# A decoder layer: cross-attention scores with 64-row products for the rest of q, both heads issued first

## The edit

`scores_b` now issues both heads' scores in one call, at the start of the unit, with all q_high products first (each head still waits for the exponential that frees its banks). The q_low products use only the 64 rows `OWN[h]` that hold anything, head 0 on rows 0 to 63 and head 1 on rows 64 to 127, in turn. The zeros in the other half of `q_low` are no longer written, and the count that TensorE waits for is lowered to match.

```diff
-            def scores_b(pg, k, it, h, u=None):
-
-                if h == 0 and u is not None:
-                    pe.wait_ge(a_expb, u * 2 + 1)
-                if it == 0 and h == 0:
+            def scores_b(pg, k, it, u=None):
+
+                if it == 0:
                     pe.wait_ge(v_pj, pg * V_PJ + V_PJ)
                     pe.wait_ge(g_pj, pg * G_PJ + G_PJ)
+                tile = slice(it * P, (it + 1) * P)
+                for h in range(2):
+                    if u is not None:
+                        pe.wait_ge(a_expb, u * 2 + h + 1)
+                    for c in range(2):
+                        pe.matmul(bank[:, 2 * h + c, 0:KH], q_high[k][:, h, tile], k_split[k][:, h, c * KH:(c + 1) * KH],
+                                  start=True, stop=False)
                 for c in range(2):
-                    for q in (q_high, q_low):
-                        last = pe.matmul(bank[:, 2 * h + c, 0:KH], q[k][:, h, it * P:(it + 1) * P],
-                                         k_split[k][:, h, c * KH:(c + 1) * KH], start=(q is q_high), stop=(q is q_low))
-                last.then_inc(pe_sb, 1)
+                    for h in range(2):
+                        last = pe.matmul(bank[:, 2 * h + c, 0:KH], q_low[k][OWN[h], h, tile],
+                                         k_split[k][OWN[h], h, c * KH:(c + 1) * KH], start=False, stop=True)
+                        if c == 1:
+                            last.then_inc(pe_sb, 1)
...
-                def next_scores(h):
-                    if it < T - 1:
-                        scores_b(pg, k, it + 1, h, u)
-                    elif slot != NB * NU - 1:
-                        scores_b(pg + 1, 1 - k, 0, h, u)
-
-                next_scores(0)
+                if it < T - 1:
+                    scores_b(pg, k, it + 1, u)
+                elif slot != NB * NU - 1:
+                    scores_b(pg + 1, 1 - k, 0, u)
                 for h in range(2):
...
-                next_scores(1)
                 if slot == 0:
                     pe.wait_ge(v_za, 2)
...
             for k in range(2):
-                for h in range(2):
-                    dve.memset(q_low[k][OTHER[h], h, :].bitcast(F32), 0.0).then_inc(v_set, 1)
                 dve.memset(vm_pair[k][:], 0.0).then_inc(v_set, 1)
```

More of the change, by code:

```diff
@@ L820, in _ @@
                 if gg == NB * G - 1:
-                    pe.wait_ge(v_set, 8)
+                    pe.wait_ge(v_set, 4)
                     pe.wait_ge(a_expa, NB * G * GT)
@@ L826, in _ @@
                         scores_a(gg + 1, t + 1)
-                    if gg == NB * G - 1 and t < 2:
-                        scores_b(0, 0, 0, t)
+                    if gg == NB * G - 1 and t == 0:
+                        scores_b(0, 0, 0)
                     if t < chunks(gg % G):
```

## What the kernel has to compute

```python
mem = _split_heads(memories @ Wm)          # 16 heads of 64, 32 memories
k = jnp.concatenate([k, mem], axis=2)      # 512 tokens + 32 memories = 544 keys
v = jnp.concatenate([v, mem], axis=2)
dots = jnp.einsum('bhid,bhjd->bhij', q, k) * scale
attn = jax.nn.softmax(dots, axis=-1)
out = jnp.einsum('bhij,bhjd->bhid', attn, v)
```

## Where the time went without the edit

| what | before |
|---|---|
| measured time, median of 3 runs (lowest to highest) | 673.9 us (672.5 to 675.28) |
| span of the profiled execution | 675.4 us |
| TensorE (PE) busy | 563.2 us, 83% |
| weight loads (PEld) busy | 446.7 us, 66% |
| VectorE (DVE) busy | 486.8 us, 72% |
| ScalarE (ACT) busy | 320.1 us, 47% |
| GpSimd (POOL) busy | 246.2 us, 36% |
| chain that ended last | PE 51%, DVE 26%, ACT 10%, DMA 5%, issue 5% |
| q_high score products (L770), x256 | 86.6 us busy, mean 355 ns |
| q_low score products (L770), x256 | 73.4 us busy, mean 304 ns |
| maxima of the scores on VectorE (L1083), x128 | 92.1 us busy; 22.2 us idle before them |

### Its profile

The page is one execution under the profiler, slowest core; times in us unless marked ns, Lnnn a source line. Parts: engine busy times, 40 slices in busy tenths (PEclk is TensorE's granted clock), DMA queues, the critical chain, the costliest instruction groups (busy, mean ns, idle before and its releaser), DMA issues.

```text
span 675.4 us, 12587 instructions
## 1 busy us (share of the span) xinstructions
PE 563.2 (83%) x4407; PEld 446.7 (66%) x4407; DVE 486.8 (72%) x1264; ACT 320.1 (47%) x841; POOL 246.2 (36%) x256
## 2 busy tenths in 40 slices
PE   4408999997799998878898889888888988889983
PEld 2407677776566776657786767777777767768741
DVE  2318988789988877777767777764877678876456
ACT  1104444443344554445665666643546656664232
POOL 4314433225434420434433554232344334441123
PEclk9558999999999999978988999879889899998977
DMA  3672550000000000000000000000000000000001
GB/s 73 77 90 62 71 73 2 1 2 1 1 1 1 1 17 1 3 16 17 17 0 16 16 16 1 17 17 1 17 17 6 11 16 16 1 1 1 1 1 31
DMA packets 19413, 12.34 MB, mean 18 GB/s; under 512 B 2585, under 2 KB 18146, under 8 KB 19362
## 3 DMA queue, kind: packets, MB, share of 16 engines
q1 hardware_dynamic: 18962, 11.52, 9.9%
q10 hardware_dynamic: 400, 0.15, 0.1%
HBM read 10.47 MB, written 1.05 MB: 17 GB/s over the span
## 4 chain that ended last, share of the span: by engine, by line
PE 51%; DVE 26%; ACT 10%; DMA 5%; issue 5%; SPq 1%; POOL 1%; DVEq 0%; POOLq 0%; ACTq 0%
PE bank L609 11%; PE bank L918 7%; PE bank L770 6%; DVE q_high L1079 6%; PE bank L669 5%; PE bank L670 5%; ACT prob_b L501 4%; DVE prob_a L1024 4%; DMA x_sb<-in_x 4%; PE bank L704 3%; PE bank L668 3%; DVE stat_b L1083 3%; PE bank L915 3%; PE bank L947 2%; ACT k_split L450 2%
## 5 line engine op out<-in xcount | busy, mean ns | idle before, releaser
L480 ACT ACTIVATE prob_a<-bank,stat_a 128x32 f32<-128x32 f32 (+15 forms) x128 | 62.1, 487 | 152.2 <-DVE stat_a L1016 151.7
L501 ACT ACTIVATE prob_b<-bank,stat_b 128x544 f32<-128x544 f32 x128 | 91.0, 712 | 68.7 <-DVE stat_b L1083 68.4
L358 POOL TENSOR_SCALAR prob_b<-prob_b,stat_b 128x544 f32<-128x544 f32 x64 | 46.2, 722 | 211.5 <-DVE stat_b L1089 210.8
L1083 DVE TENSOR_REDUCE stat_b<-bank 128x1 f32<-128x544 f32 x128 | 92.1, 719 | 22.2 <-PE bank L770 21.6
L1024 DVE TENSOR_SCALAR prob_a<-prob_a,stat_a 128x32 f32<-128x32 f32 (+15 forms) x128 | 85.7, 670 | 4.5
L770 PE MATMUL bank<-k_split,q_high 128*128 128x272 f32 x256 | 86.6, 355 | 0.0
L609 PE MATMUL bank<-ident,prob_b 128*128 128x128 f32 (+1 forms) x576 | 84.6, 291 | 1.9 <-POOL prob_b L358 1.7
L669 PE MATMUL bank<-kT,q_heads 128*128 128x288 f32 (+11 forms) x256 | 76.4, 383 | 11.5 <-POOL q_pos L342 11.5
L329 POOL TENSOR_TENSOR q_heads<-qT,head_mask 128x512 f32<-128x512 f32 x32 | 33.9, 1060 | 132.2 <-PE bank L670 130.2
L1016 DVE TENSOR_REDUCE stat_a<-bank 128x1 f32<-128x32 f32 (+15 forms) x128 | 54.4, 436 | 35.5 <-PE bank L670 35.1
L918 PE MATMUL bank<-probT_b,v_pair 128*64 128x128 f32 x1024 | 75.3, 293 | 0.0
(11 more groups left out here) (158 smaller groups left out, 1064.2 us busy)
## 6 DMA issues: line engine op xcount, KB each, us to landing
q_rep<-q_scratch SPq DMA_DIRECT2D x8, 256.0 KB
w_pair<-in_L_xattn_Wkv SPq DMA_DIRECT2D x32, 64.0 KB, 2.0
q_rep<-q_scratch SPq DMA_DIRECT2D x8, 192.0 KB
w_pair<-in_L_xattn_Wq SPq DMA_DIRECT2D x16, 64.0 KB, 1.9
w_pair<-in_L_xattn_Wm SPq DMA_DIRECT2D x16, 64.0 KB, 1.9
x_sb<-in_x SPq DMA_DIRECT2D x2, 256.0 KB, 15.5
q_rep<-q_scratch SPq DMA_DIRECT2D x8, 64.0 KB
xwo_sb<-in_L_xattn_Wo SPq DMA_DIRECT2D x1, 512.0 KB
```

The lines of the kernel that those rows point to most:

```text
L480: act.activation(prob_a[gg % 2][:, t, 0:n], bank[:, t, 0:n], ACT.Exp, bias=stat_a[:, 0, gg % 2, t:t + 1], scale=1.0, accum_out=stat_a[:, 1 ...
L501: act.activation(prob_b[i][:, h, :].rearrange("p (c n) -> p c n", c=2), bank[:, 2 * h:2 * h + 2, 0:KH], ACT.Exp, bias=stat_b[:, 0, h:h + 1 ...
L1083: dve.tensor_reduce(stat_b[:, 0, h:h + 1], bank[:, 2 * h:2 * h + 2, 0:KH], AX.XY, ALU.max, negate=True).then_inc(v_maxb, 1)
```

## Forecast, written ahead of the run

The prediction took the 64 cross-attention blocks to be bound in turn by different engines. It summed +0.5 us a pair over 16 pairs to +8 us, shaded to +6: likeliest 680 us, range 669 to 688.

## Measured

The edit cost 2.7% of the run time.

The changed kernel took 687.47 us (median of 4 runs, 684.5 to 693.05) against 673.2 us (median of 4 runs, 670.44 to 675.28). The medians are 14 us apart, 2.1%; the ratio on record, worked out from the runs and not from the two medians, is 1.0267 with a 95% interval of 1.021 to 1.0325, so the kernel is slower by 14 to 22 us. Runs more than 1.5% above the fastest of the same kernel in the same job count as slow and are left out of every ratio here. The profiled execution has a span of 691.3 us, against 675.4 us.

What follows compares the result with a forecast made beforehand.

Steps and rivals of the forecast that it cites:

- The order delays the first unit of each pair: First block of each pair: later scores and transposes lie on the path, +0.4 us; head 1's scores formerly ran free inside a wait.
- The second unit: Second block of each pair: the ScalarE chain takes perhaps +0.1 us.
- The third unit absorbs the delay: Third block of each pair: bound by the q_high casts, it absorbs the later scores and transposes, adding nothing.
- The fourth unit, TensorE's, is level: Fourth block of each pair: bound by TensorE, neither longer nor shorter.
- Two 64-row products on different halves run side by side, and two turns eat that saving: q_low products in each block: two steps instead of four save 0.24 us; two turns cost 0.25 us.
- Head 0's scores ending later: First head's scores end after six or seven products and a turn instead of four, 0.24 to 0.4 us later.
- The sum: All blocks together: +0.5 us a pair, times 16 pairs, +8 us, shaded to +6.
- the shading from 8 to 6: Total over 16 pairs: the summed +8 us was lowered to +6 us.
- The dropped fills give nothing: Fills of q_low no longer written: they fall in VectorE's early wait and give nothing.
- The other side: Turns cost next to nothing, pairs overlap fully, TensorE-bound blocks each gain 0.24 us: about 668 us; faster by over 0.5%: 0.17.

## Review

### Why the prediction was right in its direction and too small in its size

The main cause: both heads' scores are issued ahead of the transposes, so head 1's four products, which used to run behind the transposes, where TensorE had time to spare, now delay them and so the copies that end the first and second unit of every pair (a pair of heads has four units, one for each block of 128 queries). That is about 0.75 us of the 1.07 us by which a pair grew. The 64-row form adds the rest, by its turns: a turn is a change of the array from 128-row to 64-row products or back. Measured, the kernel went from 673.2 to 687.5 us; 680 us had been forecast, with a range of 669 to 688, so the rise was 14 us where 6 to 7 us were forecast. Unit lengths below are from one unit's first score product to the next's, at full clock.

- **The order delays the first unit of each pair: right, but mis-sized.** The forecast took +0.4 us there, for order and turns together. The unit grew by 0.59 us (5.42 to 6.01). With both heads first but all products over 128 rows it was still 0.50 us longer (5.92); with the order of before put back in this unit alone it was 5.42 again. All four of head 1's products, 0.12 us each, count in full, and the 64-row form adds 0.09. The forecast had these products inside TensorE's wait for VectorE; they ran ahead of it (from 411.13 us, where the wait began at 412.57), but moved away they lengthened it all the same, from 0.52 to 1.03 us.
- **The second unit: the step that failed.** The forecast gave it "perhaps +0.1", as if ScalarE's own chain hid the later transposes. It grew by 0.3 to 0.39 us (from 4.15 to 4.25, to 4.54). Before, ScalarE began its copy of the transposed probabilities 0.03 us after its copies of k, but the transposes had been ready for only about 0.2 us (they ended at 416.27, the copies of k at 416.47). The change makes them end 0.57 us later in the unit (2.34 instead of 1.77 us after its first score product), so 0.37 us of it shows. Of this the order costs 0.2 to 0.3 us: with both heads first and all products over 128 rows the unit took 4.44 us, also when the first unit had its old order back. In the changed kernel ScalarE waits 0.41 us there, and 96.4 instead of 60.9 us ahead of that copy in all.
- **The third unit absorbs the delay: right.** It is bound by VectorE's casts of q_high, which start 0.72 us into the unit and take 2.8 us in both kernels: 6.5 us before and after.
- **The fourth unit, TensorE's, is level: not quite.** It took 4.33 to 4.49 us before and 4.54 us now. With both heads first and 128 rows it took 4.45, so the row form costs 0.09 us here and the order up to 0.1 us, in some pairs only.
- **Two 64-row products on different halves run side by side, and two turns eat that saving: right, a little too kind.** Two 64-row products on one half hold TensorE 0.45 us with the turn back, and so do four on both halves, which start two by two, 0.23 us apart; so the halves run side by side, and two steps are saved. By the Trainium skill, "TensorEngine Tiling (Array Packing)", Key Properties, different tiles can load weights and multiply in parallel, and a change of mode drains the array; this case's traces agree with both. With the 64-row form put into the order of before, where no pair can form, the fourth unit took 5.05 us against 4.45, 0.15 us a turn. So two turns cost about 0.30 us, and as the whole 64-row form costs 0.09 us net in a unit bound by TensorE (4.54 against 4.45), running side by side gives back about 0.21, where the forecast had turns of 0.25 and a saving of 0.24: zero.
- **Head 0's scores ending later was named as a cost beside the transposes; it is none.** VectorE's first maximum started 1.25 us into the unit instead of 0.81. With both heads first, 128 rows and head 0's four products issued whole, it started 0.80 us in, as before the change, and all units kept the lengths that they have with both heads' q_high products first.
- **The sum.** The forecast had +0.5 us a pair and shaded 8 us to 6. By the unit lengths it is about 1.07 us a pair, of which the order is about 0.75 (0.50, 0.24 and little else) and the row form the rest; over 16 pairs 17 us. Of the missing 0.57 us a pair, 0.24 lies in the second unit, 0.2 in the first and 0.13 in the fourth, and the shading from 8 to 6 had no reason behind it. The measured difference is 14 us by the medians and 14 to 22 us by the interval of the ratio. The clock blurs it: in 13 of the 16 pairs of the two profiles (without the first, the last, and the one at the start of the second batch row) the lengths sum to 283.3 us before and 291.2 us after, 7.9 us apart, while 13 times the shortest length of each unit gives 263.4 and 278.8, 15.4 apart. The kernel before spent more of these pairs at the lower clock. In the other direction, the changed kernel's profile reaches its first score product 3.6 us later (268.04 against 264.41), in code that changed only by the dropped fills; between 50 and 100 us its granted clock was 0.88 against 0.94.
- **The dropped fills give nothing**, as forecast; they stood right ahead of VectorE's 9.01 us wait for the first self-attention scores, which takes them up. This was argued from the trace and not tried alone.
- **The other side**, turns that cost next to nothing and about 668 us, fell on the 0.15 us a turn and on the first unit, which lost 0.5 us by the order alone.

### What to carry to other kernels

Work that fills a wait is free only where it stands; before it is moved ahead of something that another engine waits for, count its full time against that engine's slack, unit by unit, and where a row shows no idle time, look up when its input was ready. A product of half the rows pays only if enough of them run together between two turns of the array: here four on two halves saved about 0.21 us and two turns cost about 0.30 us. And compare unit lengths at equal clock when run times scatter more than the effect.

### What the runs showed of the hardware that was not expected

- The order of the 64-row products makes no difference: alternating between the halves, or both of one half and then both of the other, the four hold TensorE 0.45 us, and at full clock the units agree to 0.01 us. With both of one half first in the program, the trace still has the third product starting beside the first, ahead of the second, in all 64 units: the second and the fourth, the ones that report their head's scores as done, both start in the later of two steps 0.23 us apart. What put them so stays open.
- The clock can hide an effect of this size. A wait of TensorE in the third unit was followed, in some pairs, by a stretch at the 1.2 GHz level. In the kernel before some such stretches lasted nearly 7 us and cost about 3 us; in the changed kernel they mostly lasted half as long and cost about 1.5 us (a fourth unit of 6.05 us instead of 4.54). With all products over 128 rows and the order of before in the first unit alone, which makes the pair 0.5 us shorter at full clock than with both heads first throughout, the long stretch came in seven pairs in a row, and the kernel took 685.05 us, no less than the 683.43 us with both heads first throughout.
